# Summing a quarter of the tokens ahead of the weights, splitting the first bias rows on GpSimd, and taking a stage's fourth-quarter sums ahead of its first gating

### What does this kernel compute?

```python
x = x + _L0_conv_ref(_ln_c(x), ...)   # two layer norms, two projections, sigmoid gate, mask,
                                      # two triangle products, layer norm, output projection and gate
t = t + _L0_ffn_ref(_ln_t(t), ...)    # projection, batch norm, recurrence over tokens
x = x + _L1_conv_ref(_ln_c(x), ...)   # as the first, one product, its own output gate
t = t + _L1_ffn_ref(_ln_t(t), ...)    # router over 8 experts, the best 2 weighed and summed
```

```python
h = _layernorm(x, ln1_w, ln1_b)
pi_out = h @ pi_w + pi_b
gi_logits = h @ gi_w + gi_b
g = pi_out * jax.nn.sigmoid(gi_logits) * mask[..., None]
```

### What does the change do?

In stage A, DVE's sums of quarter 0 no longer wait for the weights: the scaling of the weights becomes `scale_a`, between the sums and the squares of quarter 0. `build_a` moves behind the sums of quarter 1. It keeps the copy of the bias row out of PSUM, now first, and `w_a` and `avg4`; the nine instructions of `split_rows` and the spread into `rows_a` go to POOL, which waits for the copy (`a_copied`) and releases PE (`rows_built`). In all four stages, quarter 3 and the first three instructions of the second `take_var` (`take_spread`) stand ahead of gate(0), and the eight of `take_rstd` between scale(3) and gate(1). No other instruction is added or left out.

```diff
--- before.py
+++ after.py
@@ -208,6 +208,8 @@
         a_scaled = sem("a_scaled")
         a_repeated = sem("a_repeated")
         a_built = sem("a_built")
+        a_copied = sem("a_copied")
+        rows_built = sem("rows_built")
         w_scaled = sem("w_scaled")
         w_repeated = sem("w_repeated")
         w_kept = sem("w_kept")
@@ -315,13 +317,17 @@
             dve.wait_ge(nm.squared, q + 1)
             return dve.tensor_reduce(quarter(var, q), quarter_of(squares, q, nm.chans), AX.X, ALU.add)
 
-        def take_var(dve, nm, p):
+        def take_spread(dve, nm, p):
 
             n = nm.chans
             t, total = piece(nm, newton, p), piece(nm, sums, p)
             chain(dve, dve.scalar_tensor_tensor(t, total, -nm.scale / (n * n), total, ALU.mult, ALU.mult))
             chain(dve, dve.scalar_tensor_tensor(t, piece(nm, var, p), nm.scale / n, t, ALU.mult, ALU.add))
             chain(dve, dve.tensor_scalar(piece(nm, sd, p), t, 0.0, nm.eps, ALU.max, ALU.add))
+
+        def take_var(dve, nm, p):
+
+            take_spread(dve, nm, p)
             take_rstd(dve, nm, p)
 
         def take_rstd(dve, nm, p):
@@ -336,28 +342,33 @@
             chain(dve, dve.scalar_tensor_tensor(t, t, -0.5 * CUBIC ** 3, v, ALU.mult, ALU.mult))
             dve.scalar_tensor_tensor(y, t, 1.5 * CUBIC, y, ALU.add, ALU.mult).then_inc(nm.done, 1)
 
-        def fused_dve(dve, nm, src, ready, scale, gate, meanwhile=None, late=None, after={}):
+        def fused_dve(dve, nm, src, ready, scale, gate, between=None, meanwhile=None, late=None, after={}):
 
 
             def reduce(q):
                 take_sum(dve, nm, src, q, ready)
                 chain(dve, take_squares(dve, nm, q))
 
-            reduce(0)
+            take_sum(dve, nm, src, 0, ready)
+            if between:
+                between()
+            take_squares(dve, nm, 0)
+            take_sum(dve, nm, src, 1, ready)
             if meanwhile:
                 meanwhile()
-            reduce(1)
+            chain(dve, take_squares(dve, nm, 1))
             take_var(dve, nm, 0)
             dve.wait_ge(nm.done, 1)
             scale(0, 0, True)
             scale(1, 1, True)
             reduce(2)
             scale(2, 0, False)
+            reduce(3)
+            take_spread(dve, nm, 1)
             gate(0, 0, True)
             scale(3, 1, False)
-            reduce(3)
+            take_rstd(dve, nm, 1)
             gate(1, 1, True)
-            take_var(dve, nm, 1)
             dve.wait_ge(nm.done, 2)
             if after:
                 for g in range(4, GROUPS + 2):
@@ -673,6 +684,11 @@
 
             for e in range(EXPERTS):
                 pool.memset(rank[:, e:e + 1], float(EXPERTS - e))
+
+            pool.wait_ge(a_copied, 1)
+            split_rows(pool, then, 0, 64)
+            pool.tensor_copy(rows_a[:, :, :, :], rows[:, 0:64].rearrange("p (h o) -> p h o", h=2)
+                             .unsqueeze(2).to_broadcast([P, 2, S, C])).then_inc(rows_built, 1)
 
             def mask_gated(pj, msk, chans, per):
 
@@ -910,6 +926,7 @@
                 return f
 
 
+            pe.wait_ge(rows_built, 1)
             groups_held(pe, turn_group(pe, p_a),
                         project(p_a, "A", w_a[:, :, :, :].rearrange("p h s c -> p (h s c)"), 2))
 
@@ -1417,20 +1434,18 @@
 
             def x_ready(p):
                 dve.wait_ge(ld_x[p], 16)
-                if p == 0:
-                    dve.wait_ge(ld_a, 16 * len(weights_a()))
-                    ln_weights(0, 64, 0).then_inc(a_scaled, 1)
+
+            def scale_a():
+                dve.wait_ge(ld_a, 16 * len(weights_a()))
+                ln_weights(0, 64, 0).then_inc(a_scaled, 1)
 
             def build_a():
                 dve.wait_ge(a_repeated, 2)
                 dve.wait_ge(consts, 1)
+                dve.tensor_copy(b_full[:, 0:64], bank(6)[:, 64:128]).then_inc(a_copied, 1)
                 for h in range(2):
                     block_diag(dve, w_a[:, h, :, :], bank(6)[:, C * h:C * (h + 1)], blk4, S, C)
-                dve.tensor_scalar(avg4[:, :], bank(7)[:, 0:P], 1.0 / S, None, ALU.mult)
-                chain(dve, dve.tensor_copy(b_full[:, 0:64], bank(6)[:, 64:128]))
-                split_rows(dve, chain, 0, 64)
-                dve.tensor_copy(rows_a[:, :, :, :], rows[:, 0:64].rearrange("p (h o) -> p h o", h=2)
-                                .unsqueeze(2).to_broadcast([P, 2, S, C])).then_inc(a_built, 1)
+                dve.tensor_scalar(avg4[:, :], bank(7)[:, 0:P], 1.0 / S, None, ALU.mult).then_inc(a_built, 1)
 
 
 
@@ -1455,8 +1470,8 @@
                 ln_weights(64, 224, 1)
                 ln_weights(224, 256, 2).then_inc(w_scaled, 1)
 
-            fused_dve(dve, n_a, x, x_ready, scale_group(dve, p_a, C, x_flat), gate_a, meanwhile=build_a,
-                      late=scale_rest)
+            fused_dve(dve, n_a, x, x_ready, scale_group(dve, p_a, C, x_flat), gate_a, between=scale_a,
+                      meanwhile=build_a, late=scale_rest)
             for n, q in enumerate((1, 3)):
                 dve.wait_ge(e_turn, q + 1)
                 dve.tensor_copy(gated_t[:, 4 * q:4 * q + 4, :].rearrange("p a b -> p (a b)"),
```

### Where does the old version spend its time?

How to read it: one execution, slowest core, us unless ns; L and a number is a source line. 1 busy time by engine, 2 the same in 40 slices (tenths; PEclk the granted TensorE clock), 3 DMA queues, 4 the chain that set the end, 5 groups by cost and what they waited for, 6 DMA issues and landing times.

```text
span 351.5 us, 4445 instructions
## 1 busy us (share of the span) xinstructions
PE 239.9 (68%) x1465; PEld 176.2 (50%) x1465; DVE 246.1 (70%) x423; ACT 122.5 (35%) x224; POOL 98.0 (28%) x137
## 2 busy tenths in 40 slices
PE   1086983845088698960785987908566793989994
PEld 1074773523043598950664767908456791332321
DVE  4979467798857200049799662379999599999994
ACT  3243333235224355623342553652233132131210
POOL 4002463259300492000053662001446313020000
PEclk9999898769659699995698998976895555699999
DMA  7100000000000000000000000000002971098611
GB/s 233 31 1 1 0 2 0 1 3 0 0 0 0 3 0 0 2 3 0 0 2 0 2 0 0 2 1 0 2 1 60 208 179 34 14 206 205 175 62 60
DMA packets 6635, 13.08 MB, mean 37 GB/s; under 512 B 2774, under 2 KB 3030, under 8 KB 6614
## 3 DMA queue, kind: packets, MB, share of 16 engines
q1 hardware_dynamic: 6470, 12.81, 14.4%
q10 hardware_dynamic: 144, 0.01, 0.0%
HBM read 2.32 MB, written 2.10 MB: 13 GB/s over the span
## 4 chain that ended last, share of the span: by engine, by line
PE 44%; DVE 40%; issue 5%; ACT 4%; POOL 3%; DMA 1%; DVEq 0%; SPq 0%; POOLq 0%; ACTq 0%
DVE var L316 5%; DVE sums L308 5%; PE ps L514 5%; PE ps L1149 4%; PE ps L807 4%; PE ps L1129 4%; PE ps L803 4%; PE ps L1045 2%; DVE xn L503 2%; PE ps L1059 2%; PE ps L980 2%; PE ps L907 2%; DVE gated L1583 2%; PE ps L1141 2%; DVE sd L324 2%
## 5 line engine op out<-in xcount | busy, mean ns | idle before, releaser
L514 PE MATMUL ps<-ident,xn 128*128 128x128 f32 x176 | 38.1, 359 | 69.8 <-DVE xn L503 38.5
L514 PEld LDWEIGHTS ps<-ident,xn 128*128 128x128 f32 x176 | 27.1, 186 | 83.4 <-issue 45.6
L688 POOL TENSOR_TENSOR gated<-gated,mask_c x16 | 20.9, 1328 | 57.8 <-DVE gated L1583 57.8
L705 POOL TENSOR_TENSOR x<-x,sg 128x512 f32 x16 | 20.9, 1309 | 42.7 <-DVE sg L1613 41.2
L316 DVE TENSOR_REDUCE var<-squares 128x32 f32<-128x1024 f32 (+1 forms) x24 | 26.9, 1119 | 0.0
L523 ACT ACTIVATE xt<-ps 128x512 f32<-128x512 f32 (+1 forms) x24 | 12.6, 525 | 40.1 <-PE ps L514 40.1
L1129 PE MATMUL ps<-gated,pick 96*128 96x512 bf16 x64 | 21.3, 421 | 2.6 <-ACT gated L1355 1.2
L840 ACT ACTIVATE gated_t<-ps,bn 128x128 f32<-128x128 f32 x56 | 18.0, 366 | 13.0 <-PE ps L807 11.0
L1583 DVE TENSOR_TENSOR gated<-ps,sg 128x512 f32<-128x512 f32 (+1 forms) x16 | 16.2, 1040 | 8.0 <-ACT sg L1300 7.8
L312 ACT ACTIVATE squares<-x 128x1024 f32<-128x1024 f32 x16 | 16.7, 1053 | 13.3 <-DVE x L1568 6.3
L688 POOL TENSOR_TENSOR gated<-gated,mask_a x8 | 11.1, 1384 | 34.5 <-DVE gated L1442 34.4
(11 more groups left out here) (254 smaller groups left out, 554.2 us busy)
## 6 DMA issues: line engine op xcount, KB each, us to landing
out_gate<-gated SPq DMA_DIRECT2D x32, 128.0 KB, 2.3
x_copies<-gated SPq DMA_DIRECT2D x32, 128.0 KB, 2.3
x<-in_x_dram SPq DMA_DIRECT2D x4, 512.0 KB, 5.6
out_dram<-x SPq DMA_DIRECT2D x8, 256.0 KB, 2.2
e_full<-in_L_ffn_expert_b_dram SPq DMA_DIRECT2D x12, 1.0 KB
mask_a<-in_L_conv_mask_dram SPq DMA_DIRECT2D x1, 64.0 KB, 6.9
mask_c<-in_L_conv_mask_dram SPq DMA_DIRECT2D x1, 64.0 KB, 1.8
w_x<-in_L_ffn_expert_w_dram SPq DMA_DIRECT2D x1, 32.0 KB
```

The source lines that it names most:

```text
L514: ins = pe.transpose(bank(s)[:, t * P:(t + 1) * P], xn[:, s, t, :], ident[:, :])
L688: pool.tensor_tensor(v, v, m.to_broadcast([P, chans, n]), ALU.mult).then_inc(pj.masked, 1)
L705: pool.tensor_tensor(v, v, sg[:, s, :], ALU.add).then_inc(pj.added, 1)
```

### What were the times without the change?

| | |
|---|---|
| median of 3 runs | 352.62 us (352.32 to 354.21) |
| the profiled execution's own time | 353.25 us |
| its span, first to last instruction | 351.5 us |
| DVE busy | 246.1 us, 70% |
| PE busy | 239.9 us, 68% |
| ACT busy, POOL busy | 122.5 us, 98.0 us |
| chain that ended last | PE 44%, DVE 40%, issue 5%, ACT 4%, POOL 3%, DMA 1% |
| mean granted TensorE clock | 0.837 |

### What was expected?

DVE's order in a stage's first half was taken to bound its second half's start, POOL taking over in O. Gains 2.4 + 2.9 + 1.3 + 3.8 + 0.4 = 10.8 us off 352.62 gave 341.8 us, range 338.5 to 346.0.

### What happened to the run time?

New time over old: 0.961, so faster.

The changed kernel took 340.54 us (median of 4 runs, 339.05 to 342.12), the kernel before 353.24 us (4 runs, 352.32 to 354.21). The ratio is 0.961, with a 95% interval of 0.956 to 0.966: 12.7 us, or 3.9%, faster. The forecast was 341.8 with a range of 338.5 to 346.0. Of 27 later executions of the kernel before, run beside the experiments, 19 took 351.8 to 354.7 us and 8 took 356.3 to 358.1, which is what makes the intervals of the experiments wide; no profile shows one of the eight.

The account below looks back on a forecast made before the run.

Parts of the forecast that it names:

- The start: Stage A up to scale(0): 3.6 us from early sums and the split leaving DVE, less 1.2 contention, so 2.4 us earlier.
- I take 1.2, near to the row that shows a wait: Start of A: DVE's small `take_var` instructions lose 1.2 us beside POOL's split, bounds 0 and 1.5.
- The 1.5 that was worked out for both engines waiting: Start of A: if POOL must also wait for DVE, both alternate and the loss is 1.5 us.
- Stage A: Reordering in A: T4 0.5 us earlier, P4 1.3 earlier and 1.6 shorter at the higher clock; 2.9 us gained.
- The 1.6 of the clock: P4 in stage A takes 2.2 us instead of 3.8 because PE stays busy and the clock up.
- Stage O: Reordering in O: two stalls cost about 1.7, POOL's third group starts 1.3 us earlier and POOL is never idle from there.
- Stage C: Reordering in C: P3 at 187.1 instead of 189.47, its wait under 0.5; 3.8 us gained, 1.6 from the clock.
- Stage Z: Reordering in Z, bound by DVE from gate(0) on: gate(0) 2.4 late, 0.4 us gained, between 0 and 0.6.
- Rival 1: A and C: the clock dips at new short waits ahead of T3 and P3, 3.2 us lost, 345.0 us; chance 0.17.
- Rival 2: A and C: the late gate(1) takes the gain back, some 4.2 us stay, 348.4 us; chance 0.06.
- Rival 3: Start and O: DVE and POOL hardly meet, no loss of 1.2 and 1.7, 338.9 us; chance 0.08.
- Rivals 4 and 5: 4: clock stays low from P3 in A and C, 365.5 us, 0.03. 5: POOL's rows late, nothing gained, 0.02.

Follow-up runs that it names:

- experiment 8: Kernel before, with eight extra bf16 matmuls into an unused bank between P3 and T4 of stage A: 352.9 us, one run.
- Experiment 7: Changed kernel with a POOL memset of `rows_a` to zero in place of the nine splitting instructions and the spread: 338.75 us, one run.
- 4: Changed kernel with the new order in stages A and C only, the old one in O and Z: 343.94 us, ratio 0.972 to the kernel before.
- 10: Changed kernel with extra bf16 matmuls on PE ahead of the last-mask waits, 3 in A and 13 in C: 340.76 us, ratio 0.962 to the kernel before.
- 3: Changed kernel with `split_rows` and the spread back on DVE, early sums and new order kept: 342.7 us, ratio 0.972 to the kernel before.
- 11: Changed kernel with extra PE matmuls ahead of the last masks of A (3) and C (13) and ahead of B's first group (eleven): 338.46 us, ratio 0.958.
- 5: Changed kernel with gate(1) ahead of the eight root instructions in all four stages: 345.47 us, ratio 0.973 to the kernel before.
- 6: Changed kernel with the whole second half of the norm, root included, ahead of gate(0): 345.32 us, ratio 0.974 to the kernel before.

### Why was the prediction right?

**The bound was read rightly.** DVE's order in the first half of A and C bounded the second half's start. With the start left new and the order old (1), C is as long as before and A 0.7 shorter; with the order alone (2), C is 3.7 shorter. Over all profiles C is 44.75 to 44.82 us with the old order (before, 1 and 8) and 41.02 to 41.17 with the new, and A up to P7 is 26.36 to 27.01 against 23.82 to 23.97. These two gains, 3.6 to 3.8 and 2.4 to 3.2, repeat whatever the clock does elsewhere.

**The start: 2.4 forecast, 3.40 measured.** The step mis-sized is "I take 1.2, near to the row that shows a wait". Experiment 7 measured 0.42 for it. The row was that of a mask, one POOL instruction of 1.26 us; the split's are 0.24 to 0.53 long, and small DVE instructions beside them were drawn out by 0.1 to 0.2 at most, or not at all. The Trainium skill's page "SBUF — State Buffer", section "SBUF: two separate sides", has an exclusive lock by which the engine that starts second waits for the whole instruction of the first, POOL as well. This trace agrees only in part: DVE's at 13.47 ended just behind POOL's spread, but its first at 11.23, with two inputs in SBUF, took its usual 0.23 inside POOL's of 10.96 to 11.41, as the profile has the two. POOL's operation of line 631 took 0.53 where those of lines 630 and 632 took 0.45. The 1.5 that was worked out for both engines waiting is refuted by the 0.42. The remaining 0.2 of the gap is that `take_var` began at 11.23 and not at 11.4. The split itself was sized well: 9.54 to 13.42 for nine instructions is the forecast 3.9, the spread the forecast 0.40, and PE never waited for it.

**Stage A: 2.9 forecast, 3.18 measured**, step by step (the forecast less the 3.40 of the start): gate(0) 21.8 and 21.76; gate(1) 26.4 and 26.23; scale(4) 27.2 and 27.10; P3 27.55 and 27.39; T4 29.9 and 29.55; P4 31.1 and 30.89. The 1.6 of the clock is 1.62 in P4, and experiment 8 has the same 1.62 without the reordering. Since from P7 to the first sums of O both profiled runs took 11.88 us, the 3.18 lies wholly ahead of P7. Two things in this agreement are luck. First, the forecast took the low clock at P4 as a mark of the old order, and experiments 1 and 8 show the old order without it. Against those two the new order gains 2.4 to 2.7 up to P7, in part by another way. Their first groups ran at the lower clock for longer, and P3 moved back with them. The new order hides such a delay: counted from scale(0), P1 came 0.9 to 1.2 us later in 2, 4 and 10 than in the changed kernel's first profile, and P3 at most 0.14. Second, the other profile of the changed kernel, with its 14.73 behind P7, would have shown 0.3 for the stage instead of 3.18. In every profile of the new order (the changed kernel twice, 2, 3, 4, 7, 10 and 11) PE's distance from P3 to P7 was the same within 0.1 us, at the higher clock.

**Stage O: 1.3 forecast, 0.83 measured.** Up to POOL's third group the sum is right, 1.60 with two stalls of 1.05 and 1.20. The step that failed is that from there on POOL is never idle. PE was at the lower clock up to 75.5, the sixth gating came late, and POOL waited 0.90 us for it. Windows of the changed kernel and of experiment 2 at the same place of the stage:

```profile
72.50:75.50 3.00, 3.00 (x13) 1.61 (x12) 1.93 (x3) 0.88 (x2) 2.82 (x3) 0.50 0.00 0
```

```profile
77.75:80.75 3.00, 2.44 (x19) 1.65 (x20) 2.82 (x5) 1.49 (x4) 2.76 (x3) 0.94 0.00 0
```

Where the clock was back by then, in 2, 3, 7 and 11, O is 38.63 to 38.76 and POOL has no such wait (10, whose sixth group comes 0.15 late, has 38.98); where it wasn't, in both profiles of the changed kernel, O is 39.63 and 40.06 and the wait is there (0.90, 0.91). With the old order POOL has no wait in that half (before, 1, 4, 8; the clock was back), and O is 40.46, 39.78, 39.77 and 40.36. So the new order is worth 1.0 to 1.8 us in O when the clock comes back as early as it did with the old one, and between -0.3 and 0.8 when it doesn't. The forecast took the one profile of before for all.

**Stage C: 3.8 forecast, 3.71 measured.** P3 stands where it was forecast, and its wait is 0.53, where "under 0.5" was written. The granted clock from 179.6 to 183.3 is 1.00, which was 0.57. As in A, the clock's share hangs on the profile: in 8, with the old order, P3 ran at the higher clock behind a wait of 3.53 us, after first groups at the lower one, and C was 44.82 all the same.

**Stage Z: 0.4 forecast, 0.23 measured**, inside its bounds of 0 and 0.6.

**The sum.** 10.8 forecast, 11.1 between the profiled executions: the start gave 1.0 more, A 0.3 more, O 0.5 less, the end 0.4 less, the rest 0.1 less. The medians differ by 12.7. For the 1.6 between the two no profile shows a further effect of the change; single executions of one program lie farther apart than that (339.05 to 342.12 here), and the clock in the stretches told below would be enough for it. That the sum came so near is in part luck: the start's 1.0 too little made up for O and the end.

**The rivals.** Rival 1 (the clock dips at T3 or P3 instead) is refuted for this order: in none of its eight profiles did a group from P3 to P7 of A, or P3 of C, run at the lower clock. In other orders the clock did fall there, after idle pieces of 0.95 and 0.82 (5) and of 2.67 us (6). But idle time alone does not decide it: after 2.24 and 0.81 in the old order it fell before P4 in one profile and stayed in another (before, 1). Rival 2: gate(1) did come 1.5 late in the frame of before, and it cost nothing in the sum; in 5, where it was brought back, A was 2.4 longer. Rival 3 is nearly right for the start (0.42 lost, not 0) and wrong in O. Rivals 4 and 5 are refuted: no group ran at the lower clock behind P3 in A or C, and PE waited for no rows. What stays open is what decides when the clock comes back in O: experiment 4, with the old order there, had it back in one profile, and no run isolates it. Open too is whether the new order makes the low clock behind P7 likelier: the three profiles of the old order have 11.9 us there, and only four of the eight of the new one.

### What carries over to other kernels?

Where an engine idles ahead of one instruction and others wait for it later, move independent work in, little more than the idle time is long: with 2.12 us idle ahead of gate(0), 3.0 us of work moved there paid, 5 us did not. Judge such an order by all that waits behind it: a gate taken earlier (5) freed P3 of its wait of 1.2 us and lost 2.4 us, 1.0 by later scalings and 1.4 by the clock. Before one says what a matmul added or an order changed did to the clock, one needs more than one profile of each: a low stretch that one profile of the old order shows at P4, the next does not. Small GpSimd instructions beside small VectorE instructions cost 0.4 us in 3.2, a long one beside a single small one cost 1.05 to 1.27 us each time; don't size the first from the second.

### What did the runs show of the hardware?

- The same stretch behind the same idle time runs at either clock in different executions of one program. Behind A's last mask the granted clock was 1.00 in one profile and 0.50 in the other, with PE's matmuls ahead of it at the same times within 0.04 us, and the stage 2.9 us shorter or longer. From C's last mask to stage Z it is 22.9 or 24.3 us. Such stretches are enough for the spread of 3 us among executions of the changed kernel, though its fastest ones were not profiled, and they are larger than the changes that experiments 4 and 10 tried to measure.
- Eleven dummy matmuls ahead of B were followed by its first turned groups at the higher clock, and B was 1.7 us or more shorter than in any profile without them (11). For the others nothing is shown: behind the eight of experiment 8 the clock was 1.00, but also without them in experiment 1, and behind the three of A it was 0.56 in 10 and 1.00 in 11.
- A small VectorE instruction that meets a long mask or addition on GpSimd ends just after it, whichever it is (L336 in A and O, L338 in O), while reductions and gatings keep their length beside one (1.20 at 25.73 before, 1.03 at 27.69 in the changed kernel). Two scalings of stage C take 2.4 us beside two masks of 2.7 us together (from 170.21 and from 176.22 in the changed kernel), where the two of the earlier trace rows took 0.76.
